# Graph network stack on 8 cores: mask addition and row maximum of the first attention in one VectorE pass per head

### What does this kernel compute?

```python
# x: 128 graphs x 128 nodes x 128 features, adj: 128 x 128 x 128 of 0 and 1
feat_proj = (feats @ fc_w + fc_b).reshape(bs, n, HEADS, dim).transpose(0, 2, 1, 3)
q = feat_proj @ q_w + q_b
k = feat_proj @ k_w + k_b
logits = q + jnp.swapaxes(k, -1, -2)
masked = logits + (1.0 - adj_mat[:, None]) * NEG          # NEG = -1e9
masked = jax.nn.leaky_relu(masked, negative_slope=0.01)
attn = jax.nn.softmax(masked, axis=-1)
out = attn @ feat_proj
```

### What was edited?

S now runs eight fused instructions, one for each head: each adds the mask to 128 columns, multiplies by -1, writes the result to `logit`, and writes the minimum of its row to a column of `negmax`. The logits are thus kept negated, and the minimum is the negated maximum. SM keeps only the small operation on 128x8. S has a further wait, for the exponentials of tile b - 3, which SM had before; its wait for the maximum of tile b - 2 is gone. The leaky pass on ScalarE has a scale of -1, the one on VectorE takes the minimum in place of the maximum, and for tiles whose leaky pass ran on VectorE the exponential has a scale of -1.

```diff
-                        a.activation(prob[:, b % RP, :], logit[:, b % RT, :], ACT.Prelu, alpha=0.01)\
+                        a.activation(prob[:, b % RP, :], logit[:, b % RT, :], ACT.Prelu, scale=-1.0, alpha=0.01)\
                             .then_inc(s_leaky.sem("scalar"), 1)
...
+                        sign = 1.0 if ("LK", b) in scalar_order else -1.0
                         for h in range(HEADS):
-                            a.activation(prob[:, b % RP, cols(h)], prob[:, b % RP, cols(h)], ACT.Exp,
+                            a.activation(prob[:, b % RP, cols(h)], prob[:, b % RP, cols(h)], ACT.Exp, scale=sign,
                                          bias=negmax[:, b % RP, h:h + 1], accum_out=rowsum[:, b % RP, h:h + 1])\
...
                         if b >= RT:
                             dve.wait_ge(*s_leaky.at(b - RT))
-                            dve.wait_ge(*s_max.at(b - RT))
                         dve.wait_ge(*s_ready.at(2 * b + 1))
-                        v.tensor_tensor(logit[:, b % RT, :].rearrange("p (h j) -> p h j", h=HEADS),
-                                        two_banks(st).rearrange("p (h j) -> p h j", h=HEADS),
-                                        l0_mask[:, g % 2, cols(j)].unsqueeze(1).broadcast_to([128, HEADS, N]), ALU.add)\
-                            .then_inc(s_masked.sem, 1)
-                    elif kind == "SM":
-
-                        b = st[1]
-                        m, t = negmax[:, b % RP, :], logit[:, b % RT, :]
-                        dve.wait_ge(*s_masked.at(b))
                         if b >= RP:
                             dve.wait_ge(*exps.at(HEADS * (b - RP) + HEADS - 1))
-                        v.tensor_reduce(m, t.rearrange("p (h j) -> p h j", h=HEADS), AX.X, ALU.max, negate=True)\
-                            .then_inc(s_max.sem, 1)
-                        dve.wait_ge(*s_max.at(b))
+                        for h in range(HEADS):
+                            last = v.tensor_tensor_reduce(logit[:, b % RT, cols(h)], two_banks(st)[:, cols(h)],
+                                                          l0_mask[:, g % 2, cols(j)], -1.0, 3e38, ALU.add, ALU.min,
+                                                          negmax[:, b % RP, h:h + 1])
+                        last.then_inc(s_masked.sem, 1)
+                    elif kind == "SM":
+
+                        b = st[1]
+                        m = negmax[:, b % RP, :]
+                        dve.wait_ge(*s_masked.at(b))
                         v.scalar_tensor_tensor(m, m, 0.01, m, ALU.mult, ALU.min).then_inc(s_negmax.sem, 1)
...
-                        v.scalar_tensor_tensor(prob[:, b % RP, :], t, 0.01, t, ALU.mult, ALU.max)\
+                        v.scalar_tensor_tensor(prob[:, b % RP, :], t, 0.01, t, ALU.mult, ALU.min)\
                             .then_inc(s_leaky.sem("vector"), 1)
```

More of the change, by code:

```diff
@@ L288, in adj_gnn_stack_kernel @@
         s_ready, s_masked = signal("s_ready"), signal("s_masked")
-        s_leaky, s_max, s_negmax = shared("s_leaky", "LK"), signal("s_max"), signal("s_negmax")
+        s_leaky, s_negmax = shared("s_leaky", "LK"), signal("s_negmax")
         exps, row_inv, prob_normed = signal("exps"), signal("row_inv"), shared("prob_normed", "NM")
@@ L1249, in _ @@
                             dve.wait_ge(*s_leaky.at(b - RT))
-                            dve.wait_ge(*s_max.at(b - RT))
                         dve.wait_ge(*s_ready.at(2 * b + 1))
-                        v.tensor_tensor(logit[:, b % RT, :].rearrange("p (h j) -> p h j", h=HEADS),
-                                        two_banks(st).rearrange("p (h j) -> p h j", h=HEADS),
-                                        l0_mask[:, g % 2, cols(j)].unsqueeze(1).broadcast_to([128, HEADS, N]), ALU.add)\
-                            .then_inc(s_masked.sem, 1)
+                        if b >= RP:
+                            dve.wait_ge(*exps.at(HEADS * (b - RP) + HEADS - 1))
+                        for h in range(HEADS):
[3 more added lines that the diff above has]
+                        last.then_inc(s_masked.sem, 1)
                     elif kind == "SM":
                         b = st[1]
-                        m, t = negmax[:, b % RP, :], logit[:, b % RT, :]
+                        m = negmax[:, b % RP, :]
                         dve.wait_ge(*s_masked.at(b))
-                        if b >= RP:
-                            dve.wait_ge(*exps.at(HEADS * (b - RP) + HEADS - 1))
-                        v.tensor_reduce(m, t.rearrange("p (h j) -> p h j", h=HEADS), AX.X, ALU.max, negate=True)\
-                            .then_inc(s_max.sem, 1)
-                        dve.wait_ge(*s_max.at(b))
                         v.scalar_tensor_tensor(m, m, 0.01, m, ALU.mult, ALU.min).then_inc(s_negmax.sem, 1)
```

### What does the profiler show before the change?

How to read it: one execution, slowest core, us unless ns; L and a number is a source line. 1 busy time by engine, 2 the same in 40 slices (tenths; PEclk the granted TensorE clock), 3 DMA queues, 4 the chain that set the end, 5 groups by cost and what they waited for, 6 DMA issues and landing times.

```text
span 262.8 us, 5343 instructions; the slowest of 8 cores (261.3 to 262.8 us)
## 1 busy us (share of the span) xinstructions
PE 235.7 (90%) x1658; PEld 157.9 (60%) x1658; DVE 219.0 (83%) x487; ACT 204.2 (78%) x537; POOL 142.1 (54%) x155
## 2 busy tenths in 40 slices
PE   6499779798799998999999979999999899999791
PEld 2387346587576786779697556664555355545440
DVE  1118999999999999999997988886586789878975
ACT  1325999799999998999996797958787667766650
POOL 4006199989675579986567746167643532114010
PEclk9558999999999999999999999999999999999998
DMA  5995000000000000000000000000000000000022
GB/s 95 208 279 171 4 1 0 2 0 2 2 1 2 0 1 2 1 2 0 4 0 0 4 0 2 0 2 0 1 4 0 1 2 0 0 2 0 9 76 80
DMA packets 7534, 6.33 MB, mean 24 GB/s; under 512 B 337, under 2 KB 6865, under 8 KB 7506
## 3 DMA queue, kind: packets, MB, share of 16 engines
q1 hardware_dynamic: 5394, 4.94, 7.8%
q10 hardware_dynamic: 2112, 1.05, 1.3%
HBM read 4.94 MB, written 1.05 MB: 23 GB/s over the span
## 4 chain that ended last, share of the span: by engine, by line
PE 43%; POOL 17%; DVE 14%; issue 11%; ACT 9%; DMA 4%; DVEq 1%; SPq 0%; POOLq 0%; ACTq 0%
PE banks L486 9%; PE banks L488 8%; PE banks L487 8%; PE banks L626 4%; DMA fc_sb<-in_fc 4%; ACT prob L872 3%; PE banks L734 3%; PE banks L721 3%; POOL ln_rstd_t L1032 2%; DVE negmax L1263 2%; POOL prob L1077 2%; PE banks L700 2%; POOL diff_t L1104 2%; POOL l_mask_t L1060 2%; POOL diff_t L1111 2%
## 5 line engine op out<-in xcount | busy, mean ns | idle before, releaser
L872 ACT ACTIVATE prob<-prob,negmax 128x128 f32<-128x128 f32 x128 | 49.4, 394 | 0.9 <-DVE negmax L1266 0.9
L1077 POOL TENSOR_TENSOR prob<-prob,rowinv 128x512 f32<-128x512 f32 x31 | 32.8, 1079 | 8.3 <-DVE rowinv L1281 8.1
L626 PE MATMUL banks<-u_t,probT 128*128 128x128 f32 x256 | 31.3, 277 | 1.4 <-DVE probT L1287 1.4
L626 PEld LDWEIGHTS banks<-u_t,probT 128*128 128x128 f32 x256 | 29.9, 192 | 2.6 <-DVE probT L1287 1.8
L872 ACT ACTIVATION_READ_ACCUMULATOR prob<-prob,negmax 128x1 f32 x128 | 24.8, 194 | 0.0
L1124 POOL TENSOR_TENSOR hs_lo<-hs,hs_hi 128x512 f16<-128x512 f32 x8 | 10.0, 1246 | 24.8 <-ACT hs_hi L990 12.0
L488 PE MATMUL banks<-hs_hi,whh_lo 128*128 128x512 f16 x60 | 22.7, 379 | 0.0
L487 PE MATMUL banks<-hs_lo,whh_hi 128*128 128x512 f16 x60 | 22.7, 379 | 0.0
L488 PE MATMUL banks<-agg_hi_t,wih_lo 128*128 128x512 f16 x60 | 22.7, 379 | 0.0
L487 PE MATMUL banks<-agg_lo_t,wih_hi 128*128 128x512 f16 x60 | 22.7, 379 | 0.0
L486 PE MATMUL banks<-hs_hi,whh_hi 128*128 128x512 f16 x60 | 22.7, 379 | 0.0
(11 more groups left out here) (199 smaller groups left out, 676.1 us busy)
## 6 DMA issues: line engine op xcount, KB each, us to landing
xw<-in_x SPq DMA_DIRECT2D x4, 256.0 KB, 8.8
fc_sb<-in_fc SPq DMA_DIRECT2D x2, 512.0 KB, 9.6
adj_in<-in_adj SPq DMA_DIRECT2D x4, 256.0 KB, 9.7
out<-xw ACTq DMA_DIRECT2D x4, 256.0 KB, 2.4
weight_sb<-in_weight SPq DMA_DIRECT2D x1, 589.0 KB, 9.8
gru_sb<-in_gru SPq DMA_DIRECT2D x1, 512.0 KB, 9.2
k_rows<-in_q_select SPq DMA_DIRECT2D x1, 256.0 KB, 8.8
fcb_sb_kq<-in_fcb SPq DMA_DIRECT2D x1, 128.0 KB, 9.7
```

Of the source, the lines that this page charges most:

```text
L626: last = mm(bank_of(st)[:, 0:D], probT[:, b % RPT, cols(h)], u_t[:, b % RU, cols(h)], start=(h == 0), stop=(h == HEADS - 1))
L872: a.activation(prob[:, b % RP, cols(h)], prob[:, b % RP, cols(h)], ACT.Exp, bias=negmax[:, b % RP, h:h + 1], accum_out=rowsum[:, b % RP, h ...
L1077: p.tensor_tensor(four(prob[:, b % RP, c]), four(prob[:, b % RP, c]), rowinv[:, b % RP, 4 * half:4 * half + 4].unsqueeze(2) .broadcast_to( ...
```

### What were the times without the change?

| what | before |
|---|---|
| median of 3 runs (lowest to highest) | 264.17 us (263.91 to 287.14) |
| profiled execution: its own time, its span | 264.59 us, 262.8 us |
| spans of the 8 cores | 261.3 to 262.8 us |
| granted TensorE clock, mean of each core | 0.969 to 0.976 |
| busy TensorE, VectorE, ScalarE, GpSimd | 235.7, 219.0, 204.2, 142.1 us |
| chain that ended last: TensorE, GpSimd, VectorE, ScalarE | 43, 17, 14, 9% of the span |
| steps S of the first attention, first to last | 23.9 to 113.2 us |

### Did it help?

Change in run time: +1.4%.

The changed kernel took 267.43 us (median of 4 runs, 267.15 to 268.15) against 264.04 us. The ratio is 1.014 with a 95% interval of 1.0127 to 1.0153: slower by 1.4%, inside the forecast range and less than 2%. All eight cores are late alike: their spans are 264.0 to 265.4 us, before 261.3 to 262.8 us.

A forecast was written before the change was run, and what follows sets the result against it. VectorE, never free between 40 and 130 us, was taken as the bound. Its work changed by -0.6 us over 16 tiles; with later banks and about 1 us of waiting, 2 to 3 us more overall: 266 us, range 259 to 275.

The forecast's parts named there:

- The price of a head: Each fused 128-column pass on VectorE: 0.20 us plus 0.08 us for its maximum, 2.24 us a tile against 2.28 us before.
- the strongest way to the other side: VectorE's pass writes the maximum itself: 1.6 us a tile, VectorE loses 11 us, 258.5 us; faster by over 2%: 0.16.
- The two rivals: Pass and maximum read not overlapping, about 273 us (slower by over 2%: 0.36); pass writing maximum itself, 258.5 us (faster: 0.16).
- VectorE time removed reaches the end in part: Between 40 and 130 us VectorE is never free, so time added reaches the end nearly in full, time removed only partly.
- The wait for the exponentials, moved from the maximum to the addition: At the fourth tile, VectorE's new wait for the first tile's exponentials costs about 1 us once.
- The fused pass itself: Fused work stands where the addition stood, so PSUM banks and ScalarE's leaky pass come about 1.1 us later each tile.
- its 2 to 3 us: Total added to the kernel by later PSUM banks and leaky pass, earlier maximum and the fourth tile's wait: 2 to 3 us.

### Why was the prediction right in its range and wrong in its reasons?

The time, 267.43 us, lay in the range of 259 to 275 us, 1.4 us above the 266 us forecast. That it came so near is in part luck: the sum had errors against each other, and the largest of the costs that were measured does not stand in it.

**The price of a head was wrong.** It was put at 0.20 us for the pass and 0.08 us for the read of the maximum, 2.24 us a tile, about what was there before. The read is there, as a separate instruction of 82 ns, but it begins together with the next pass: a head adds 0.21 us, a tile 1.69 us. The premise of the strongest way to the other side (1.6 us a tile, 11 us less on VectorE, 258.5 us) was nearly met, with 9.4 us less, and the time still went up. The two rivals were also added up a little low: from 264.17 us, 9.6 us more gives 273.8 us and not 273, and 5.5 us less gives 258.7 us.

**The step that failed is "VectorE time removed reaches the end in part", read as busy time that comes off the total.** VectorE was busy 98% of the time from 40 to 130 us, but ScalarE (28.1 to 29.1 us of each 30) and TensorE (26.1 to 29.5 us) were nearly as full, and each runs a fixed list. When VectorE's next step waits for one of them, time freed on VectorE becomes idle time: over those 90 us its idle time grew from 1.4 to 5.3 us. Other instructions of VectorE took more of it: on core 1 six of them grew by 5.9 us together, so that its busy time fell by 3.4 us and not by 9.4 us. One place gave about 1.0 us back. There ScalarE had waited 0.89 us for a maximum whose small scaling took 1.05 us beside GpSimd's layer norm; with the maximum out of the pass itself that wait is gone. It was outweighed.

**The main cause of the 3.4 us is that VectorE's steps finish at other times: one waits earlier in the list (0.9 us), one now meets GpSimd (1.5 us), and each fused pass ends later than the addition did (1.0 us in all).** How much each costs is read from the lag of ScalarE: by how much later the same instruction starts than in the kernel before. Near the end it is 3.5 us.

- **The wait for the exponentials, moved from the maximum to the addition: 0.9 us.** The forecast was about 1 us. In the old kernel with that wait alone moved, 264.94 us against 263.80 us, the lag at the end is 0.9 us: well priced. In the changed kernel VectorE stood still for 1.65 us at it, and a fourth buffer for the maxima, which avoids it, took the lag from 3.5 to 2.6 us (ratio 1.0102 instead of 1.014).
- **A collision with GpSimd: 1.5 us.** X1, a residual step of VectorE with two SBUF inputs, took 3.13 us instead of 0.63 us, because it now began while GpSimd was at work on its k rows, themselves 2.95 us instead of 1.89 us long beside VectorE's leaky pass. The prediction had nothing of this. With GpSimd's next division held back until X1 had ended, the lag was 1.9 us instead of 3.5 us on the five cores whose TensorE stayed at a granted clock of 1.00. In both overlaps it was the instruction begun later that grew: the k rows began 0.01 us behind the leaky pass, which kept its 1.21 us, and X1 began 2.36 us behind the k rows. The fused pass, which reads PSUM and one SBUF input, was never longer than 292 ns on the slowest core.
- **The fused pass itself: about 1.0 us.** With the fourth buffer and both collisions avoided by two waits, the lag at the end is 0.9 to 1.1 us and the kernel took 265.08 us, a ratio of 1.0053. With only the last eight tiles fused, where X1 and the k rows kept their old lengths, the lag is 0.9 us and the kernel took 265.06 us against 263.59 us. The pass holds its PSUM banks for 1.69 us where the addition held them for 1.14 us, and TensorE's wait for one bank grew from 0.26 to 0.81 us. The forecast named this effect, with 1.1 us a tile, and left 1.6 to 2.6 us of its 2 to 3 us for it without working them out. It was 0.55 us a tile, and it is paid where TensorE is waiting for that bank, not 16 times. Two later steps of VectorE that grew by 0.4 and 0.9 us beside GpSimd (to 1.12 and 1.51 us) may hold some of this rest, and that was not tested.

These three add up to the 3.5 us within 0.1 us, and so they do in each combination that was run, once a fourth effect is told apart that hits some cores only.

- **TensorE's clock, 1.1 to 1.2 us where the collision with X1 is taken away.** Waiting for the late k rows TensorE had idled for 2.3 us. With X1 kept apart, the granted clock then fell from 1.00 to 0.50 on three of eight cores, and they ended with a lag of 3.1 to 3.2 us where the other five had 1.9 us. With the fourth buffer as well it fell on five cores, which had 2.2 to 2.3 us where the other three had 1.0 to 1.1 us. The slowest core sets the time, so the two versions measured 267.03 and 265.87 us. With VectorE made to wait 1.93 us in addition, the k rows were early, TensorE idled for 1.2 us only, its clock fell on no core there, and the time was 265.08 us (ratio 1.0053, 1.0032 to 1.0074, against 1.0073, 1.0051 to 1.0094). In the changed kernel itself the clock fell to 0.50 there on one core of eight, and with the fourth buffer alone on six, and cost them nothing that can be seen, as the long X1 ended later still. Why it falls on one core and not on another behind the same idle time stays open.

The timed medians stand 0.0 to 0.6 us off these lags, which come from one execution of each kernel. The 0.4 us by which the second tile's leaky pass starts later, since two fused passes stand ahead of it, was seen in the lag of every version with all tiles fused but was not tested by itself.

### What carries over to other kernels?

On a kernel with three engines nearly full and fixed lists, count what a fusion does to the time at which each waiting engine gets its operand or its bank, before counting the busy time it saves: here 9.4 us saved on VectorE's two passes went with 3.4 us lost. Here the step that frees the buffer also computed something more from it: it kept the PSUM banks 1.69 us instead of 1.14 us, and it inherited the waits of both halves (1.65 us of idle time at the fourth tile); check the ring of each output that moved forward. After any shift, compare the durations of identical instructions in the two traces: here X1, grown from 0.63 to 3.13 us, named the collision. When an experiment falls short of what it should give back, look at every core before giving up the cause: here a delay of 1.5 us was taken away on all eight cores, and three of them lost 1.2 us of it again where TensorE's granted clock fell to 0.50.

### What did the runs show of the hardware?

- VectorE's add with minimum over 128 columns from PSUM, 128 times in the changed kernel: 285 ns recorded on average, 0.21 us from one start to the next, with the 82 ns read of the accumulator beginning together with the next pass. On ScalarE the exponential of the same size and the read of its sum take 394 and 194 ns (same kernel).
- X1 did not end between GpSimd instructions that followed each other without a gap. In the changed kernel, core 1, it began at 66.92 us, GpSimd's k rows ended at 67.51 us, and X1 ended only at 70.05 us, 0.54 us behind the second of two divisions. With the divisions held back by a wait, X1 took 1.14 us and ended 0.56 us behind the k rows.
- In two of these overlaps most of the time of the other instruction was lost: the k rows needed 1.06 us more beside a leaky pass of 1.21 us (changed kernel), and the scaling of 128x8, also with two SBUF inputs, took 1.05 us instead of 0.17 us beside a GpSimd instruction of 1.04 us (kernel before).
- With four buffers for the maxima and GpSimd's division held behind X1, TensorE idled for 2.3 us on all eight cores. On five of them the granted clock fell from 1.00 to 0.50, from 0.2 us before the end of this idle time to 1.1 us after it, and the same matmuls took 0.63 us instead of 0.38 us. With the leaky pass held back as well, TensorE idled for 1.2 us there and the clock fell on none.
